# Adjacency-and-experts kernel: padded user rows, small loads on another queue, a bias by TensorE, six raw places

### Which function is being tuned?

```python
# x (10000,128), adj (10000,10000), all float32
h = item_feat @ W_item.T + b_item                    # (10000,128)
b = layernorm(x) @ W_user.T + b_user
x = x + relu(adj @ h + b)
z = layernorm(x)
logits = z @ Wg + bg + bias                          # 8 experts
top 2 of the logits, softmax over the two -> combine (t, 8)
hid = relu(einsum('td,edh->teh', z, W1) + b1)        # 8 experts x 256
y = einsum('teh,ehd->ted', hid, W2) + b2
out = x + einsum('ted,te->td', y, combine)
```

### What was edited?

- The row-wise copy of the user features (`x`) is laid out for 128 rows in memory, three of them zero, and all 128 are loaded.
- The later loads of `x`, those of `xT`, the expert weights, the constants, the selector and b2 are issued by ScalarE, at slots of its own order; SyncE keeps the adjacency, the item features, the first `x` and the stores.
- For ten of the twenty groups of h the bias is the first product into the group's PSUM bank: a matrix that is one in two rows, times the high and the low part of the bias in those rows. ScalarE then takes the high part straight from PSUM.
- `raw` has six places, `adj_hi` keeps five; `xln_hi` and `xln_lo` lie in the memory of `rows` and `cols`, which makes the room. One more chunk is loaded ahead.
- All tables of slots are new; the last part has 263 slots behind the adjacency instead of 187.

```diff
-RING, LO_RING = 5, 4
+RING, HI_RING, LO_RING = 6, 5, 4
...
-ADJ_BEHIND_ITEMS = {3: (0, 1), 4: (2,), 5: (3,), 6: (4,)}
+ADJ_BEHIND_ITEMS = {3: (0, 1), 4: (2,), 5: (3,), 6: (4, 5)}
...
-H_MADE = [-18, -14, -10, -6, -2, 2, 8, 13, 13, 17, 20, 22, 27, 30, 36, 42, 42, 43, 51, 58]
-H_LOW = [-17, -13, -9, -5, -1, 2, 11, 13, 15, 19, 23, 23, 29, 30, 37, 45, 45, 45, 52, 61]
-
+H_MADE = [-18, -14, -10, -6, -2, 0, 7, 11, 12, 16, 23, 26, 26, 30, 34, 39, 42, 42, 52, 68]
+H_LOW = [-9, -9, -8, -4, 0, 1, 9, 14, 16, 19, 23, 28, 29, 33, 34, 42, 43, 44, 55, 69]
+
+H_BIAS_FIRST = (8, 9, 10, 11, 12, 14, 15, 17, 18, 19)
+H_PARTS = 2
...
-SMALLS, SMALLS_LOW = 8, 26
-LOAD_X = [None, 72, ONE + 52]
-LOAD_XT = [57, ONE + 61, TWO + 34]
...
-LAYER2 = [[ONE + i for i in (49, 54, 56, 60, 66, 70, 74)] + [TWO + i for i in (3, 4, 5, 10, 17, 26, 35, 36, 39)],
-          [TWO + i for i in (66, 72, 73)] + [TAIL_SLOT + i for i in (1, 5, 6, 7, 8, 9, 11, 14, 15, 18, 23, 29, 38)],
-          [TAIL_SLOT + i for i in (54, 60, 62, 66, 74, 75, 82, 90, 95, 114, 126, 131, 132, 146, 162, 173)]]
...
+SMALLS, SMALLS_LOW = 9, 57
+LOAD_X = [None, ONE + 9, ONE + 37]
+LOAD_XT = [52, ONE + 64, TWO + 49]
...
+X1 = [ONE + 1, TWO + 1, TAIL_SLOT + 2]
+TURN_X1 = [ONE + 2, TWO + 8, TAIL_SLOT + 3]
...
+GATE = [ONE + 12, TWO + 32, TAIL_SLOT + 32]
+ROUTE_TOP = [ONE + 12, TWO + 37, TAIL_SLOT + 38]
+ROUTE_EXP = [ONE + 12, TWO + 40, TAIL_SLOT + 48]
+TURN_C = [ONE + 18, TWO + 51, TAIL_SLOT + 63]
+SPREAD = [ONE + 23, TWO + 53, TAIL_SLOT + 67]
...
+W_LOAD = [18, 31, 58] + [ONE + i for i in (15, 22, 25, 29, 49)]
+W_SPLIT = [21, 38] + [ONE + i for i in (1, 16, 25, 41, 49, 52)]
+W_LOW = [38, 49, 78] + [ONE + i for i in (16, 21, 24, 46, 49)]
...
+LAYER2 = [[ONE + i for i in (51, 58, 59, 60, 66, 71, 76, 78)] + [TWO + i for i in (0, 3, 5, 28, 32, 38, 39, 56)],
+          [TAIL_SLOT + i for i in (0, 6, 7, 8, 9, 14, 16, 18, 25, 29, 48, 59, 61, 78, 93, 97)],
+          [TAIL_SLOT + i for i in (112, 121, 134, 142, 150, 151, 156, 161, 176, 183, 199, 206, 210, 222, 239, 255)]]
...
-        adj_hi = sb("adj_hi", [P, RING, SLOT_COLS], F32R)
+        adj_hi = sb("adj_hi", [P, HI_RING, SLOT_COLS], F32R)
...
+        ones_rows = ln_lo[:, 0:P]
+        bias_rows = ln_hi[:, :]
...
-            def load_x(b):
-                if b > 0:
-
-                    sp.wait_ge(x_turned, b)
-                sp.dma_start(x_rows[0:U, 0:PARTS[b], :].rearrange("p q d -> p (q d)"), x[b])\
-                  .then_inc(x_loaded, 16)
...
-                    load_x(0)
+                    sp.dma_start(x_rows[:, 0:PARTS[0], :].rearrange("p q d -> p (q d)"), x[0])\
+                      .then_inc(x_loaded, 16)
...
-            sp.dma_start(cst[:, :], consts).then_inc(const_loaded, 16)
-            sp.dma_start(select_raw, selector).then_inc(select_loaded, 16)
-            sp.dma_start(x1T[0:CR, 0, S_B2:S_END], start[0:CR, S_B2:S_END]).then_inc(b2_loaded, 16)
...
-                for t in range(min(4, TILES - 4 * g)):
+                n = min(4, TILES - 4 * g)
+                biased = g in H_BIAS_FIRST
+                if biased:
+                    pe.wait_ge(bias_made, 1)
+                    pe.matmul(h_sums[g % len(h_sums)][:, 0:n * D], ones_rows, bias_rows[:, 0:n * D], start=True, stop=False)
+                for t in range(n):
                     mm = pe.matmul(h_sums[g % len(h_sums)][:, t * D:(t + 1) * D],
-                                   hid_sb[:, g % ITEMS, t * P:(t + 1) * P], wiT, start=True, stop=True)
+                                   hid_sb[:, g % ITEMS, t * P:(t + 1) * P], wiT, start=not biased,
+                                   stop=not biased or t == n - 1)
...
+            def load_x(b):
+                act.wait_ge(x_turned, b)
+                act.dma_start(x_rows[:, 0:PARTS[b], :].rearrange("p q d -> p (q d)"), x[b])\
+                   .then_inc(x_loaded, 16)
+
+            def load_xT(b):
+                if b > 0:
+
+                    act.wait_ge(x1_ready, b)
+                if b < 2:
+
+                    act.wait_ge(w_lo_made, (2, W_PIECES)[b])
+                act.dma_start(xT_sb[:, 0:WIDTHS[b]], xT[b]).then_inc(xT_loaded, 16)
+
+            def load_w(i):
+                if i == 0:
+
+                    act.wait_ge(select_made, 1)
+                if i == 3:
+
+                    act.wait_ge(x1_ready, 1)
+                if i >= 2:
+
+                    act.wait_ge(w_lo_made, i - 1)
+                act.dma_start(w_raw[i], (w1, w2)[i % 2][:, quarter(i // 2)]).then_inc(w_loaded[i], 16)
...
-                if c >= RING:
-                    act.wait_ge(chunk_used, c - RING + 1)
+                if c >= HI_RING:
+                    act.wait_ge(chunk_used, c - HI_RING + 1)
                 n *= WIDTHS[b]
-                copy(adj_hi[:, c % RING, 0:n], raw[:, c % RING, 0:n]).then_inc(hi_ready, 1)
+                copy(adj_hi[:, c % HI_RING, 0:n], raw[:, c % RING, 0:n]).then_inc(hi_ready, 1)
...
-                act.wait_ge(h_full, g + 1)
+                if g in H_BIAS_FIRST:
+                    act.wait_ge(h_made, g + 1)
+                else:
+                    act.wait_ge(h_full, sum(i not in H_BIAS_FIRST for i in range(g + 1)))
...
+            def h_parts():
+                act.wait_ge(rows_made, 1)
+                act.activation(bias_rows.rearrange("p (t d) -> p t d", d=D), b_item.broadcast_to([P, 4, D]), ACT.Identity,
+                               scale=two_rows[:, :]).then_inc(bias_hi_made, 1)
...
+            act.dma_start(cst[:, :], consts).then_inc(const_loaded, 16)
+            act.dma_start(select_raw, selector).then_inc(select_loaded, 16)
+            act.dma_start(x1T[0:CR, 0, S_B2:S_END], start[0:CR, S_B2:S_END]).then_inc(b2_loaded, 16)
             for s in range(SLOTS):
+                if s in W_LOAD:
+                    load_w(W_LOAD.index(s))
+                for b in range(BLOCKS):
+                    if s == LOAD_X[b]:
+                        load_x(b)
+                    if s == LOAD_XT[b]:
+                        load_xT(b)
...
+            def h_parts():
+                dve.wait_ge(const_loaded, 16)
+                dve.tensor_tensor(two_rows[:, :], ident[:, 0:1], ident[:, QUAD:QUAD + 1], ALU.add).then_inc(rows_made, 1)
+                dve.wait_ge(rows_made, 1)
+                dve.tensor_copy(ones_rows, two_rows[:, :].broadcast_to([P, P]))
+                dve.wait_ge(bias_hi_made, 1)
+                low = slice(QUAD, QUAD + 1)
+                dve.tensor_tensor(bias_rows[low, :].rearrange("p (t d) -> p t d", d=D), b_item[low].broadcast_to([1, 4, D]),
+                                  bias_rows[low, :].rearrange("p (t d) -> p t d", d=D), ALU.subtract).then_inc(bias_made, 1)
...
-                    if s == H_MADE[g]:
+                    if s == H_MADE[g] and g not in H_BIAS_FIRST:
...
-            feed[f"x{b}_dram"] = np.ascontiguousarray(
-                x[mine].reshape(PARTS[b], U, D).transpose(1, 0, 2).reshape(U, PARTS[b] * D))
+            rows = np.zeros((P, PARTS[b] * D), f32)
+            rows[0:U] = x[mine].reshape(PARTS[b], U, D).transpose(1, 0, 2).reshape(U, PARTS[b] * D)
+            feed[f"x{b}_dram"] = rows
```

More of the change, by code:

```diff
@@ L123 @@
-LAYER2 = [[ONE + i for i in (49, 54, 56, 60, 66, 70, 74)] + [TWO + i for i in (3, 4, 5, 10, 17, 26, 35, 36, 39)],
-          [TWO + i for i in (66, 72, 73)] + [TAIL_SLOT + i for i in (1, 5, 6, 7, 8, 9, 11, 14, 15, 18, 23, 29, 38)],
-          [TAIL_SLOT + i for i in (54, 60, 62, 66, 74, 75, 82, 90, 95, 114, 126, 131, 132, 146, 162, 173)]]
-HIGH_BY_VECTOR = [(0, 1, 3, 4, 7, 8), (1, 2, 3, 5, 15), (0, 5, 6, 8, 10, 12)]
-LOW_BY_VECTOR = [(2, 6, 7), (1, 2, 11, 15), (3, 5, 6, 7, 10, 12, 14, 15)]
-SLOTS = TAIL_SLOT + 187
+SMALLS, SMALLS_LOW = 9, 57
@@ new lines @@
+LOAD_X = [None, ONE + 9, ONE + 37]
+LOAD_XT = [52, ONE + 64, TWO + 49]
+X_BIAS = [76, ONE + 74, TWO + 71]
+X_STATS = [None, ONE + 21, ONE + 41]
+X_ROOT = [None, ONE + 2, ONE + 27]
+X_SHIFT = [35, ONE + 24, ONE + 49]
+X_NORM = [37, ONE + 33, ONE + 50]
+TURN_X = [54, ONE + 38, ONE + 63]
+XLN_LO = [59, ONE + 43, ONE + 68]
+USER = [67, ONE + 49, TWO + 6]
+X1 = [ONE + 1, TWO + 1, TAIL_SLOT + 2]
+TURN_X1 = [ONE + 2, TWO + 8, TAIL_SLOT + 3]
+X1_SHIFT = [ONE + 3, TWO + 13, TAIL_SLOT + 6]
+X1_NORM = [ONE + 4, TWO + 17, TAIL_SLOT + 11]
@@ new lines @@
+TURN_LN = [ONE + 7, TWO + 23, TAIL_SLOT + 13]
+LN_LO = [ONE + 16, TWO + 27, TAIL_SLOT + 19]
+GATE = [ONE + 12, TWO + 32, TAIL_SLOT + 32]
[3 more added lines that the diff above has]
+SPREAD = [ONE + 23, TWO + 53, TAIL_SLOT + 67]
+RESULT = [TWO + 57, TAIL_SLOT + 98, TAIL_SLOT + 257]
+STORE = [TAIL_SLOT + 15, TAIL_SLOT + 99, TAIL_SLOT + 262]
+W_LOAD = [18, 31, 58] + [ONE + i for i in (15, 22, 25, 29, 49)]
@@ new lines @@
+W_SPLIT = [21, 38] + [ONE + i for i in (1, 16, 25, 41, 49, 52)]
+W_LOW = [38, 49, 78] + [ONE + i for i in (16, 21, 24, 46, 49)]
+LAYER1 = [[ONE + i for i in (21, 23, 28, 29, 31, 44, 46, 50, 54, 55, 62, 64, 67, 75)] + [TWO + i for i in (8, 10)],
```

(52 more changed lines are left out.)

### Where does the old version spend its time?

One profiled execution on the slowest core, in us unless ns is written; L12 is line 12 of the kernel. 1 busy time (PEld: TensorE's weight loads), 2 busy tenths in 40 slices (PEclk: granted clock), 3 DMA queues, 4 the chain that ended last, 5 costly groups with the idle time before them and its releaser, 6 DMA issues.

```text
span 264.9 us, 3797 instructions; the slowest of 8 cores (255.1 to 264.9 us)
## 1 busy us (share of the span) xinstructions
PE 233.2 (88%) x1226; PEld 196.6 (74%) x1226; DVE 214.4 (81%) x386; ACT 170.4 (64%) x244; POOL 61.5 (23%) x52
## 2 busy tenths in 40 slices
PE   3679869997539977978999999999999999999995
PEld 2679769987328855757878888888777788786883
DVE  0578977798469869779989899899959977989994
ACT  1346555576357746759668977986559557756761
POOL 0100001021003310360450205221002015953551
PEclk9979979999858997999999999999999999999999
DMA  6999998997997996999999999998999910001001
GB/s 142 287 327 322 204 339 244 270 295 174 291 307 218 242 360 212 260 289 301 285 344 274 291 298 307 317 318 272 283 274 325 319 41 2 1 0 38 3 0 39
DMA packets 20232, 60.37 MB, mean 228 GB/s; under 512 B 2239, under 2 KB 3964, under 8 KB 20214
## 3 DMA queue, kind: packets, MB, share of 16 engines
q1 hardware_dynamic: 20214, 60.14, 74.3%
HBM read 59.49 MB, written 0.64 MB: 227 GB/s over the span
## 4 chain that ended last, share of the span: by engine, by line
PE 56%; DMA 24%; DVE 10%; ACT 4%; issue 3%; SPq 1%; DVEq 0%; ACTq 0%
DMA raw<-adjT_dram 15%; PE acc L428 12%; PE acc L430 12%; PE acc L429 12%; DMA x_rows<-x_dram 5%; DVE adj_lo L745 5%; DMA hid_sb<-itemT_dram 3%; PE hid L428 3%; PE hid L430 3%; PE hid L429 3%; PE hid L441 2%; PE y L428 2%; ACT adj_hi L577 2%; PE y L430 2%; PE y L429 2%
## 5 line engine op out<-in xcount | busy, mean ns | idle before, releaser
L577 ACT ACTIVATE adj_hi<-raw 128x1000 fp32r<-128x1000 f32 (+1 forms) x110 | 108.5, 991 | 48.8 <-DMA raw<-adjT_dram 43.5
L745 DVE TENSOR_TENSOR adj_lo<-raw,adj_hi 128x1000 fp32r<-128x1000 f32 x98 | 119.5, 1234 | 19.2 <-ACT adj_hi L577 15.6
L428 PE MATMUL acc<-adj_hi,h_hi 128*128 128x500 f32 (+1 forms) x234 | 87.7, 375 | 7.9 <-DVE adj_lo L745 3.9
L430 PE MATMUL acc<-adj_hi,h_lo 128*128 128x500 f32 (+1 forms) x234 | 84.6, 361 | 0.0
L429 PE MATMUL acc<-adj_lo,h_hi 128*128 128x500 f32 (+1 forms) x234 | 84.5, 361 | 0.0
L428 PEld LDWEIGHTS acc<-adj_hi,h_hi 128*128 128x128 f32 x234 | 45.9, 196 | 15.4 <-issue 5.6
L430 PEld LDWEIGHTS acc<-adj_hi,h_lo 128*128 128x128 f32 x234 | 45.8, 196 | 6.2
L429 PEld LDWEIGHTS acc<-adj_lo,h_hi 128*128 128x128 f32 x234 | 45.9, 196 | 4.3
L691 POOL TENSOR_TENSOR hid_lo<-hid_sb,hid_hi 128x250 fp32r<-128x250 f32 (+1 forms) x25 | 28.7, 1156 | 75.7 <-ACT hid_hi L577 48.5
L611 ACT ACTIVATE pre<-hid,cst 128x250 f32<-128x250 f32 (+1 forms) x32 | 18.0, 567 | 7.2 <-PE hid L430 4.7
L441 PE MATMUL hid<-x1T,hid_sb 128*128 128x128 f32 x80 | 14.0, 330 | 8.5 <-DMA hid_sb<-itemT_dram 4.5
(11 more groups left out here) (121 smaller groups left out, 303.3 us busy)
## 6 DMA issues: line engine op xcount, KB each, us to landing
raw<-adjT_dram SPq DMA_DIRECT2D x97, 500.0 KB, 6.1
hid_sb<-itemT_dram SPq DMA_DIRECT2D x19, 256.0 KB, 7.8
x1T<-w_dram SPq DMA_DIRECT2D x4, 256.0 KB, 6.9
xT_sb<-w_dram SPq DMA_DIRECT2D x4, 256.0 KB, 7.3
x_rows<-x_dram SPq DMA_DIRECT2D x2, 250.0 KB
xT_sb<-xT_dram SPq DMA_DIRECT2D x2, 250.0 KB, 5.8
raw<-adjT_dram SPq DMA_DIRECT2D x2, 250.0 KB, 4.6
raw<-adjT_dram SPq DMA_DIRECT2D x1, 375.0 KB, 6.6
```

The lines of the kernel that those rows point to most:

```text
L428: pe.matmul(out, hi, m_hi, start=start, stop=False)
L430: return pe.matmul(out, lo, m_hi, start=False, stop=stop)
L577: return act.activation(out, in_, ACT.Copy)
L745: last = dve.tensor_tensor(adj_lo[:, c % LO_RING, 0:n], raw[:, c % RING, 0:n], adj_hi[:, c % RING, 0:n], ALU.subtract)
```

### What were the times without the change?

| | |
|---|---|
| time, median of 3 runs (lowest, highest) | 265.29 us (265.21, 266.67) |
| profiled execution: its time, span of its slowest core | 266.88 us, 264.9 us |
| spans of the eight cores | 255.1 to 264.9 us |
| busy: PE, PEld, DVE, ACT, POOL | 88%, 74%, 81%, 64%, 23% |
| bytes moved, mean rate over the span | 60.37 MB, 228 GB/s |
| ACT idle ahead of the high part of h (10 of 128x512) | 14.7 us, ended by the bias addition on DVE |

### What was predicted before the run?

The prediction took the stream of adjacency chunks to bound the kernel before 125 us and TensorE after. Gains of 2.5, 1, 0.5, 0.5 and 0.5 us gave 265.3 - 5.0 = 260.3 us; it predicted 260.5 us, range 256.5 to 266.5 us.

### What happened to the run time?

The edit cost 1.6% of the run time.

| | before | changed |
|---|---|---|
| time, median of 4 runs (lowest, highest) | 265.68 us (265.21, 266.67) | 269.77 us (267.95, 271.75) |
| ratio | | 1.0164, 95% interval 1.0107 to 1.022 |
| profiled execution: its time, span of its slowest core | 266.88 us, 264.9 us | 267.95 us, 266.0 us |
| bytes moved, mean rate | 60.37 MB, 228 GB/s | 60.38 MB, 227 GB/s |

The changed kernel is slower by 1.6%; 260.5 us was forecast. Its profiled execution is the fastest of its four runs, so the two profiles lie closer together than the medians.

A forecast was written before the change was run, and what follows sets the result against it.

The forecast's parts named there:

- Chunks set the time up to 125 us, TensorE after it: Whole kernel: the adjacency stream bounds it before 125 us; from there TensorE, busy 29.54 of 30 us in 160 to 190 us.
- The flow of 275 GB/s: Adjacency stream before 125 us: five places of 0.5 MB in flight over some 9 us give about 275 GB/s.
- nothing in the change takes products away there: From 125 us on, where TensorE sets the time at 0.2 us a product: the change removes no products.
- A sixth raw place is worth 2.5 us: Adjacency stream: 20% more in flight, mostly turned into longer landings; 2.5 of TensorE's 16.8 us idle gained.
- Padded rows bring the first x sooner, 1 us: Start, where x_rows takes 5.74 us and holds VectorE until 7.95 us: an even 128 rows land sooner, 1 us gained.
- Small loads on ScalarE's queue gain 0.5 us: Load queues: small loads no longer stand ahead of chunks in SyncE's queue but may hold ScalarE; 0.5 us gained.
- strongest case against: First 125 us: ScalarE stands at small loads or behind queued transfers, chunks come late, 269 us; slower by over 1% given 0.13.
- Bias by TensorE gains 0.5 us: Stage where both engines have idle time: ten bias additions leave VectorE, ten products come to TensorE; 0.5 us gained.
- The new order of the end gains 0.5 us: End: more of block 1's second layer covers the last block's router, where TensorE idles about 3 us; 0.5 us gained.

### Why was the prediction wrong?

The forecast was 260.5 us, faster; measured were 269.8 us, 1.6% slower. The main cause is a pair of steps that it counted as gains of 0.5 us each: the small loads on ScalarE's queue, and the new order of the work. Small loads issued by ScalarE cost 3.3%: with all else of the change but the old order of work, the kernel took 261.4 us (0.986 of before) when SyncE issued them and 270.1 us (1.018) when ScalarE did, each ratio to the kernel before on the same chip. The new tables of slots cost 2.0%: with SyncE issuing, the old order took 261.4 us and the new one 267.6 us (1.005). The two do not add up: either one alone takes away the 1.4% that the rest of the change gains, and with ScalarE issuing both orders cost the same.

| time over before | SyncE issues | ScalarE issues |
|---|---|---|
| old order | 0.986 | 1.018 |
| new order | 1.005 | 1.016 (the change) |

- *Chunks set the time up to 125 us, TensorE after it.* Right. With six places and the old order block 2 took 69.6 or 69.7 us on every core, and TensorE was busy for all of it; before it took 69.7 to 71.5 us, so the stream cost up to 2 us there as well. The flow of 275 GB/s was got from one load of 9.12 us taken for the rule; the median landing of a chunk before was 6.1 us, so part of a place's round is waiting for its readers and not transfer. That nothing in the change takes products away there was a slip: the new tables moved 13 from block 2 into block 1.
- *A sixth raw place is worth 2.5 us.* Right in mechanism; its size depends on the order. With the old order and SyncE issuing, the place, the bias products and the padded rows gave 1.4% together, 3.8 us where 4.0 us was counted for the three. The place alone was not measured there, but the other two gave little, so most of the 3.8 us is probably its own. Under the new order, with the weights loaded early, five places took 278.6 us (1.041) and six 266.4 us (1.002), 10 us by the ratios.
- *Padded rows bring the first x sooner, 1 us.* Too big. On the slowest cores the load took 5.74 us before and 5.61 us after, behind the same loads; on the mean of eight cores VectorE's first step on x began at 7.90 us before and 7.53 us after, 0.4 us sooner. The Trainium skill, DMA: Bandwidth & Descriptors, section "Why a DMA increments its semaphore by 16 and not by 1", says that a transfer is spread over the largest number of engines up to 16 that divides its dimension, by which 125 rows would use 5 and 128 use 16. The 0.4 us is all that the traces show of it here.
- *Small loads on ScalarE's queue gain 0.5 us.* This step failed, in its sign. SyncE makes nothing itself and waits mostly for raw places (121 us on the slowest core before), so its order runs ahead of ScalarE's: with the tables of before, five of the eight loads of weights went out 1.3 to 4.6 us longer before ScalarE took their high part when SyncE issued them (the other three within 1 us). ScalarE issues and waits in one order, so the slots between a load and its use are all the time that the load has: in the changed kernel one load of weights was issued at 46.95 us and landed 9.53 us later, and ScalarE stood idle 5.84 us with the high parts of the chunks behind. On the mean of eight cores it stood 11.3 us at weights, before 1.7 us. Two different edits of the change took most of the loss away: five weight loads issued earlier (266.4 us, 1.002) and all small loads back at SyncE (267.6 us, 1.005). Under the new order the issue by ScalarE thus cost 1.1%, under the old one 3.3%. The prediction had named this as its strongest case against, ScalarE standing and chunks late, at 269 us, and given it 13%; the profile of before had a sign of its price, median landings of 6.9 and 7.3 us for the two kinds of weight loads. The Trainium skill, same page, section "Issuing engines are not separate DMA queues", says that issuing from several engines saves only the issuing time, as all transfers run on the same 16 engines. The trace agrees: the kernel moved 228 GB/s before and 227 GB/s after. An issue of weights took SyncE 0.43 to 0.53 us and ScalarE 0.33 us (medians), so there was little to win.
- *Bias by TensorE gains 0.5 us.* Not seen. Without the products the kernel took 268.4 us (1.011), with them 269.8 us (1.016), intervals overlapping. They bring a wait for the constants, 3.1 us on VectorE and 3.4 us on ScalarE, that was not counted.
- *The new order of the end gains 0.5 us.* The end alone is neutral: block 2 and the part behind it took 113.3 us with either order when there were six places. What failed is that only the end was priced. The tables are new everywhere, and with SyncE issuing the new ones let block 1 end at 147.4 us instead of 142.2 us. As far as one profile of each tells, half of these 5.2 us arise in block 0, with the same number of products. In block 1, 13 more products (three pieces of block 0's expert layers and four transposes, moved in from block 2) keep TensorE busy 1.8 us longer. Block 2 and the part behind it won nothing by losing them, 113.3 us with either tables. What the rest is stays open.

Also open: with ScalarE issuing and the weights early, the late order of before took 269.6 us (1.013) and the new late order 266.4 us (1.002), though the waits for weights were small in both (1.6 and 0.9 us a core). And under the old order not all of ScalarE's cost is waiting: up to the end of block 1, 6.6 us later with ScalarE issuing, TensorE was idle 3.9 us longer and took 2.7 us longer over the same products, at a granted clock of 0.92 instead of 0.94 in block 1. That the issue by ScalarE costs is shown by changing it alone; how much of it goes through the waits for weights is not shown under the old order.

### What carries over to other kernels?

Before a load moves to another engine's queue, ask how far ahead of its consumer the old issuer ran; where issuer and consumer become one in-order engine, the distance in program order has to cover the landing under load (4.9 to 9.6 us for the weights here), and what is saved is an issue of 0.3 to 0.5 us. A rewritten schedule is a change of its own: price each of its stages, not the one that looks interesting, and test it apart from the structure, as a gain of 1.4% was hidden here in a net loss of 1.6%. Taking work out of a stage that the stream bounds shortened next to nothing here (block 2 took 70.2 us with 25 products less and 70.7 us with them), and moving work from one stage to the next was neutral where TensorE bounded both (113.3 us). A stage time of one profile is worth no more than its noise: two kernels alike up to there ended block 1 2.2 us apart.

### What did the runs show of the hardware?

- One more place of 0.5 MB for the stream raised its rate though the transfer engines showed busy 0.94 already. With the weights loaded early, in 75 to 125 us and on the mean of eight cores, 269 GB/s flowed with five places and 287 GB/s with six, at a busy share of 0.94 in both; in 160 to 200 us 292 and 314 GB/s, at 0.96 and 0.97. A busy share near 1 did not mean that the rate was exhausted.
- Most of the extra depth turned into longer landings: the median of the chunk loads, mean of eight cores, was 6.2 us with five places and 7.2 us with six, 16% more for 20% more places. What was left was still worth 10 us.
